# Routing from fp16 halves, first expert loads inside the attention's block, and states within quarters of 32 tokens

### What is the reference?

```python
# 1 conditioning
ctx    = causal_ema(x, tau_ctx)
gated  = x * sigmoid(concat([x, ctx]) @ Wg.T + bg)
mod    = 0.5 + sigmoid(gelu(x @ Wn1.T + bn1) @ Wn2.T + bn2)          # 32 values a token
traces = [causal_ema(gated * mod[..., d], tau[d]) for d in range(32)]
temporal = einsum('dbtc,dc->btc', traces, softmax(blend, axis=0))
out    = (gelu(x @ Wsoma.T + bsoma) * sigmoid(temporal @ Wtemp.T + btemp)) @ Wout.T
cond   = layer_norm(out) * gamma + beta
# 2 linear attention of 16 heads (phi = relu(. @ RF)), x = x + attention(cond)
# 3 per-language adapter and layer norm: y; router: scores = softmax(y @ router_w), top 2 of 8
# 4 experts: each expert takes its first 512 tokens for either choice, gelu(xe @ w1) @ w2,
#    times the score, added into out
```

### What does the change do?

Three changes in one. (a) The state at the end of a sub-block is summed over the tokens of its quarter of 32 tokens alone, so a group of 128 columns is a matmul over 64 rows, and two groups (quarters 0 and 3, then 1 and 2) go to the two row halves of TensorE. The last state of a quarter also carries on: the rows of `state_w` from 96 up hold it, ScalarE copies and scales it, GpSimd adds it once, and `outputs` waits for that.

```diff
-        def state(pe, i, b, k):
-            n = 4 * b + k
-            if n >= 2:
-                wait(pe, state_done, i, n - 1)
...
-            for q, (a, w) in enumerate(PASSES):
-                last = pe.matmul(states[n % 2][:], blk_h[:, b % 2, a, cols(k)], gated_h[:, b % 2, w, :],
-                                 start=(q == 0), stop=(q == 2))
-            last.then_inc(state_mm.sem, 1)
+        QUARTERS = ((0, 3), (1, 2))
+        carried = slice(3 * D, P)
+        def states_of(pe, i, b, pair):
+            for n in (4 * b + 2 * pair, 4 * b + 2 * pair + 1):
+                if n >= 2:
+                    wait(pe, state_done, i, n - 1)
...
+            for q, (a, w) in enumerate(PASSES):
+                for half, k in enumerate(QUARTERS[pair]):
+                    rows = slice(64 * half, 64 * half + 64)
+                    last = pe.matmul(states[half][:], blk_h[rows, b % 2, a, cols(k)], gated_h[rows, b % 2, w, :],
+                                     start=(q == 0), stop=(q == 2))
+                    if q == 2:
+                        last.then_inc(state_mm.sem, 1)
 
         def outputs(pe, i, b):
             wait(pe, state_done, i, 4 * b + 4)
+            wait(pe, carry_done, i, b + 1)
...
-                last = pe.matmul(y_bank[D * k:D * k + D, :], decay_out[:], state_w[:, k, :], start=True, stop=True)
+                rows = slice(0, 3 * D if k == 0 else P)
+                last = pe.matmul(y_bank[D * k:D * k + D, :], decay_out[rows, :], state_w[rows, k, :], start=True, stop=True)
...
+        def scalar_carry(act, i, b):
+            wait(act, state_done, i, 4 * b + 1)
+            act.activation(state_w[carried, 2, :], state_w[carried, 0, :], ACT.Copy)
+            act.activation(carry_w[carried, :], state_w[carried, 0, :], ACT.Copy,
+                           scale=decay_out[carried, D - 1:D]).then_inc(carry_copied.sem, 1)
...
-            dve.tensor_tensor(state_w[:, k, :], states[k % 2][:], blend_rows[:], ALU.mult).then_inc(state_done.sem, 1)
+        def blended(dve, k, rows, bank_of):
+            return dve.tensor_tensor(state_w[rows, k, :], bank_of[rows, :], blend_rows[rows, :], ALU.mult)
...
+                    if m == 3:
+                        wait(pool, carry_copied, i, s + 1)
+                        wait(pool, state_done, i, 4 * s + 2)
...
+                        pool.tensor_tensor(state_w[carried, 3, :], state_w[carried, 3, :], carry_w[carried, :],
+                                           ALU.add).then_inc(carry_done.sem, 1)
```

```diff
-            for c in range(CH):
-                last = pe.matmul(bank[5][:, 0:8], yt[:, c * P:c * P + P], wr[:, c, :], start=(c == 0), stop=(c == CH - 1))
+            for i, (c, (a, w)) in enumerate(itertools.product(range(CH), (*PASSES, (1, 1)))):
+                last = pe.matmul(bank[5][:, 0:8], yt[:, a, c * P:c * P + P], wr_h[:, c, w, :], start=(i == 0), stop=(i == 4 * CH - 1))
...
+            if C:
+                link(y_copied, C)
+                dve.tensor_tensor(yt[:, 1, :], bank[6][:], yt[:, 0, :], ALU.subtract).then_inc(yt_lo.sem, 1)
...
-                dve.tensor_reduce(neg_max, bank[5][:, 0:8], AX_X, ALU.max, negate=True).then_inc(max_done.sem, 1)
+                dve.tensor_reduce(top_raw[:], bank[5][:, 0:8], AX_X, ALU.max).then_inc(raw_done.sem, 1)
+                link(raw_done, C)
+                dve.tensor_scalar(neg_max, top_raw[:], -1.0 / WS, None, ALU.mult).then_inc(max_done.sem, 1)
```

```diff
                 setup_sync(sp)
                 run(sp, sync_slot)
+                wait(sp, k_mm, TRIPS - 1, 2 * G)
+                for c in range(4):
+                    sp.dma_start(start.stage[:, c, :], experts[0][c]).then_inc(start.stage_in[c].sem, 16)
+                for stored in slot_out:
+                    wait(sp, stored, TRIPS)
+                sp.dma_start(start.slot_sb[:], slots.rearrange("(p q k e) w -> p q k e w", q=G, k=2, e=EXPERTS)).then_inc(start.slots_in.sem, 16)
...
                 run(act, scalar_slot)
+                wait(act, v_mm, TRIPS - 1, 2 * G)
+                for i in range(2):
+                    start.weight_hi_plain(act, 0, i)
+                    start.weight_hi_sums(act, 0, i)
+                    start.weight_hi_last(act, 0, i)
+                act.activation(hf[:, 0:1], half_pow[:], ACT.Gelu_apprx_tanh)
...
                 run(dve, vector_slot)
+                wait(dve, kv_mm, TRIPS - 1, G)
+                for i in range(2):
+                    start.weight_sums(dve, 0, i)
+                    start.weight_lo_plain(dve, 0, i)
+                    start.weight_lo_rest(dve, 0, i)
...
                 run(pool, pool_slot)
-                for stored in (*sum_out, *tok_out, *slot_out):
+                for stored in (*tok_out, *slot_out):
                     wait(pool, stored, TRIPS)
+                wait(pool, start.slots_in, 1)
+                start.gathers(pool, tokens, 0, 0, 0)
+                for stored in sum_out:
+                    wait(pool, stored, TRIPS)
```

More of the change, by code:

```diff
@@ L88, in three_passes, with state_windows @@
     return last
+def state_windows():
+    first, end = np.zeros(NL, int), np.zeros(NL, int)
+    for k in range(4):
+        for j in range(3):
+            first[4 * k + j], end[4 * k + j] = D * k, D * k + L * (j + 1)
+    first[3::4], end[3::4] = (0, 0, 64, 64), (64, 32, 64, 96)
+    return first, end
 def constant_tables():
@@ L95, in constant_tables @@
     n_ctx = t[None, :] - s
-    n_blk = np.repeat(L * np.arange(NL) - 1, D)[None, :] - s
+    first, end = (np.repeat(v, D)[None, :] for v in state_windows())
+    n_blk, m_blk = end - 1 - s, (s >= first) & (s < end)
     p32 = (t // D)[:, None]
-    n_out = np.arange(D)[None, :] - L * p32 + 1
+    n_out = np.arange(D)[None, :] - L * ((p32 + 1) % 4) + 1
+    m_out = (n_out >= 1) & ((n_out <= L) | (p32 == 3))
     parts = {
@@ L456, in lag_products @@
             last.then_inc(lag_mm.sem, 1)
-        def state(pe, i, b, k):
-            n = 4 * b + k
-            if n >= 2:
-                wait(pe, state_done, i, n - 1)
[L462 to L466, removed]
+        QUARTERS = ((0, 3), (1, 2))
[4 more added lines that the diff above has]
+                    wait(pe, state_done, i, n - 1)
+                elif i == 0:
+                    wait(pe, ctx_lo, 1, n + 1)
+                else:
+                    wait(pe, zn_done, i - 1, 3 + n)
+            if pair == 0:
                 wait(pe, blk_lo, i, b + 1)
@@ L1004, in attention_phase @@
 def attention_phase(nc, table, cond_t, x, WqT, WkT, RF, Wv, Wo, b_out, ffn_bias, lang, A1, A2, rows3,
-                    router, out, tokens, slots):
+                    router, out, tokens, slots, start, experts):
     _, AT = constant_tables()
@@ L1020, in attention_phase @@
         bank = [ctx.enter_context(nc.psum_tensor(f"a_bank{i}", [P, 512], F32)) for i in range(8)]
[L1023 to L1026, removed]
+        w1_flat = start.w1[:].rearrange("p i s c h t -> p (i s c h t)")
+        w2_flat = start.w2[:].rearrange("p f h n -> p (f h n)")
+        quarter = CH * 2 * HD
+        wk = start.stage[:].rearrange("p c n -> p (c n)").bitcast(F16).rearrange("p (c h n) -> p c h n", c=CH, h=2)
+        wv, wq = (w1_flat[:, i * quarter:i * quarter + quarter].rearrange("p (c h n) -> p c h n", c=CH, h=2) for i in range(2))
+        wo = w1_flat[:, 2 * quarter:3 * quarter].rearrange("p (k h n) -> p k h n", k=HP, h=2)
         wr = sb("wr", [P, CH, 8])
[L1028 to L1031, removed]
+        wr_h = sb("wr_h", [P, CH, 2, 8], F16)
+        cst = sb("cst", [P, 20])
+        ident = start.ident[:]
+        expert, choice, cur_token, dump = cst[:, 0:16], cst[:, 16:18], cst[:, 18:19], cst[:, 19:20]
         before = sb("before", [P, P], F16)
@@ L1100, in attention_phase @@
         loads_a = (
-            (cst[:, P:P + 20], table[:, AT["expert"][0]:AT["dump"][1]]),
+            (cst[:], table[:, AT["expert"][0]:AT["dump"][1]]),
             (ident, table[:, AT["ident"][0]:AT["ident"][1]]),
@@ L1782, in _, with expert_phase @@
                 run(pool, pool_slot)
-                for stored in (*sum_out, *tok_out, *slot_out):
+                for stored in (*tok_out, *slot_out):
                     wait(pool, stored, TRIPS)
-def expert_phase(nc, table, tokens, slots, weights, out):
-    EXPERTS, FC, Q = 8, 16, 4
+                wait(pool, start.slots_in, 1)
+                start.gathers(pool, tokens, 0, 0, 0)
+                for stored in sum_out:
+                    wait(pool, stored, TRIPS)
+def expert_phase(nc, tokens, weights, out, start):
+    Q = 4
     PAIRS, H = FC // 2, GT // 2
-    _, AT = constant_tables()
     PASSES_ALL = 2 * EXPERTS
@@ L1806, in expert_phase @@
         chain, second, third = (bank[i][:, 0:H] for i in range(3))
[L1807 to L1812, removed]
+        stage, w1, w2, xg = start.stage, start.w1, start.w2, start.xg
+        stage_in, w_sums, w_hi, w_lo = start.stage_in, start.w_sums, start.w_hi, start.w_lo
```

(45 more changed lines are left out.)

184 lines of the change are left out of this document (120 added, 64 removed).

### What did one profiled run look like?

How to read it: one execution, slowest core, us unless ns; L and a number is a source line. 1 busy time by engine, 2 the same in 40 slices (tenths; PEclk the granted TensorE clock), 3 DMA queues, 4 the chain that set the end, 5 groups by cost and what they waited for, 6 DMA issues and landing times. The chain is left out here.

```text
span 2963.1 us, 50170 instructions
## 1 busy us (share of the span) xinstructions
PE 2827.5 (95%) x19668; PEld 1656.9 (56%) x19668; DVE 1879.4 (63%) x4159; ACT 1157.9 (39%) x2259; POOL 808.0 (27%) x887
## 2 busy tenths in 40 slices
PE   6999999997899999999998399999999999999998
PEld 3454555543555555555555266666666666666665
DVE  6566666665556556556556476767676767766663
ACT  6443334433433233323322244444444444444441
POOL 2444443333134325234334211111111111111100
PEclk9999999999999999999999599999999999999999
DMA  4001101000523223223222443435443444444431
GB/s 172 29 15 43 44 29 43 15 15 29 192 90 104 85 77 114 76 82 109 75 73 87 115 127 90 117 81 120 91 115 94 103 100 107 96 99 107 101 68 15
DMA packets 190572, 247.75 MB, mean 84 GB/s; under 512 B 132304, under 2 KB 133024, under 8 KB 185600
## 3 DMA queue, kind: packets, MB, share of 16 engines
q1 hardware_dynamic: 154368, 153.92, 17.7%
q0 software_dynamic: 26752, 73.83, 10.5%
q10 hardware_dynamic: 9216, 16.78, 1.5%
HBM read 175.24 MB, written 42.34 MB: 73 GB/s over the span
## 5 line engine op out<-in xcount | busy, mean ns | idle before, releaser
L2049 PE MATMUL e_bank<-e_w,e_hh 128*128 128x512 f16 x3072 | 725.5, 379 | 1.7 <-DVE e_ys L2145 1.4
L2003 PE MATMUL e_bank<-e_xs,e_w 128*128 128x256 f16 x5376 | 655.4, 274 | 49.1 <-DMA e_xs<-e_x_rows 40.5
L2003 PEld LDWEIGHTS e_bank<-e_xs,e_w 128*128 128x128 f16 x5376 | 526.7, 98 | 198.4 <-DMA e_xs<-e_x_rows 41.9
L2049 PEld LDWEIGHTS e_bank<-e_w,e_hh 128*128 128x128 f16 x3072 | 299.9, 98 | 285.0 <-DVE e_ys L2145 3.3
L2197 POOL COPY e_take<-e_slot_sb 128x4 int32<-128x4 int32 x16 | 3.8, 241 | 870.3 <-DVE e_x_rows L1985 866.2
L2133 DVE CAST e_hh<-e_hf 128x512 f16<-128x512 f32 x256 | 109.0, 426 | 152.1 <-ACT e_hf L2103 89.1
L887 POOL TENSOR_TENSOR c_acc<-c_acc,c_lagged 128x448 f32<-128x448 f32 (+6 forms) x224 | 170.9, 763 | 120.5 <-DVE c_lagged L783 105.3
L2135 DVE TENSOR_TENSOR e_hh<-e_hf,e_hh 128x512 f16<-128x512 f32 x256 | 177.3, 693 | 8.8
L86 PE MATMUL a_bank<-a_wk,a_ct 128*128 128x512 f16 x768 | 176.0, 379 | 0.0
L86 PE MATMUL a_bank<-a_wv,a_ct 128*128 128x512 f16 x768 | 175.9, 379 | 0.0
L86 PE MATMUL a_bank<-a_wo,a_ot 128*128 128x512 f16 x768 | 172.9, 382 | 0.7 <-DVE a_ot L1638 0.7
(11 more groups left out here) (274 smaller groups left out, 4793.4 us busy)
## 6 DMA issues: line engine op xcount, KB each, us to landing
e_stage<-in_experts_dram SPq DMA_DIRECT2D x128, 512.0 KB, 3.7
c_xt_in<-in_x_t_dram SPq DMA_DIRECT2D x8, 1024.0 KB, 7.6
c_x_in<-in_x_dram SPq DMA_DIRECT2D x8, 1024.0 KB, 4.8
cond_t<-c_prod_h SPq DMA_DIRECT2D x8, 1024.0 KB, 3.8
a_ct<-cond_t SPq DMA_DIRECT2D x32, 256.0 KB, 4.1
a_xr<-in_x_dram SPq DMA_DIRECT2D x32, 256.0 KB, 3.6
out_dram<-a_xo ACTq DMA_DIRECT2D x32, 256.0 KB, 2.0
tokens<-a_y ACTq DMA_DIRECT2D x32, 256.0 KB, 2.0
```

Of the source, the lines that this page charges most:

```text
L2003: last = pe.matmul(out, w1[:, j, a, c, w, :], xs[:, k, b, x, c, :], start=(start and n == 0), stop=(n == 5), skip_group_check=not start)
L2049: last = pe.matmul(bank[4 + q][:], hh[:, f % 4, a, q * P:q * P + P], w2[:, f, w, :], start=(f == 0 and i == 0), stop=(f == FC - 1 and i == 2))
```

### What were the times without the change?

| what | value |
|---|---|
| device time, median of 3 | 2962.78 us |
| the profiled execution's own time / its span | 2964.95 / 2963.1 us |
| TensorE busy | 2827.5 us, 95% |
| VectorE, ScalarE, GpSimd busy | 63%, 39%, 27% |
| 250 to 790 us (trips of part 1): TensorE, VectorE, GpSimd busy | 506.7, 328.3, 208.5 us of 540 |
| 830 to 1600 us (slots of the attention): TensorE, VectorE busy | 770.0, 462.5 us of 770 |
| 1636 to 1684 us (from the attention to the experts): TensorE busy, granted clock | 6.2 us of 48, 0.53 |

### Faster or slower?

Change in run time: -1.3%.

The changed kernel takes 2924.13 us (median of 4 runs, 2921.48 to 2928.71), the kernel before in the same session 2962.89 us (2960.73 to 2964.86). The ratio is 0.9871, with a 95% interval from 0.9854 to 0.9888: 38.8 us less. The profiled execution of the changed kernel, the longest of the four, took 2928.71 us with a span of 2926.9 us; TensorE is busy 2786.0 us of it (95%), VectorE 65%, ScalarE 41%, GpSimd 29%.

A forecast was written before the change was run, and what follows sets the result against it. The prediction took TensorE as the bound in the trips and the attention's slots. It summed 41.6 (states) - 2 (waits, GpSimd) - 1 (drain) + 3 (boundary), about 41 us, to 2921 us, range 2908 to 2942.

The forecast's parts named there:

- That TensorE is the bound in both stretches, so that its time counts in full.: In the trips and attention's slots: TensorE busy for all of 830 to 1600 us, so work taken off shortens the end.
- That 64-row matmuls in the two row halves run together.: In the state matmuls: halves side by side overlap, as the attention's 64-row matmuls at 19 ns each were taken to show.
- That half of the states' time goes, 41.6 us less 2.: In 32 blocks of 12 state matmuls, 83 us: full overlap saves 41.6 us, less 2 us for waits and GpSimd's work.
- The filler of 1.3 us that was to cover the second pair's wait: In the states' blocks: the second pair waits for both blends of the first, which the 1.3 us filler just covers.
- That 16 fp16 matmuls of 8 columns take as long as the 8 float32 ones.: In the slots' routing: 16 fp16 matmuls take 0.91 us, the 8 float32 ones 0.9 to 1.0 us; no gain, no loss.
- The 1 us to be lost in the drain: In the drain after the slots: the routing's extra VectorE steps cost about 1 us.
- That the table's read and the gathers stay on the chain and only start a little earlier.: At the boundary before the experts: read (4.58 us) and last gather (7.25 us) stay, started earlier with less traffic; 3 us gained.

The follow-up runs named there:

- the states' part alone: The kernel before with only the states' part (pairs over 64 rows, carried part on ScalarE and GpSimd), routing and experts' start as before: 2945.72 us, ratio 0.9937.
- the routing's alone: The kernel before with only the routing's part of the diff (fp16 halves, 16 matmuls of 8 columns): 2952.90 us, ratio 0.9959.

### Why was the prediction right in sum and wrong in its terms?

The time was forecast at 2921 us and measured at 2924.13 us, but from other terms: the states were to give 39.6 us and gave 18.2, the routing was to give nothing and gave 13.4, the experts' start was to give 3 us and gave about 8 (by difference; no run has it alone). That the 21.4 us that the states fell short were nearly made up by the other two is luck. The main cause of the gain is thus twofold, TensorE time taken out of part 1 and out of the attention's slots: with the states' part alone the kernel took 19.0 us less, with the routing's alone 11.9 us less.

**That TensorE is the bound in both stretches, so that its time counts in full.** Right in the slots: an attention slot took 21.04 us (1406.64 to 1427.68), where one of before took 21.50 (1436.78 to 1458.28), shorter by the 0.46 us that its routing matmuls lost (0.86 to 0.40 us). In the stretch from the first slot's products to the last slot's lie 29 of the 32 routings: 29 times 0.46 is 13.3 us, and the stretch became 13.4 us shorter. In the first seven trips it holds but for the carried part, and in the last trip it does not (both below).

**That 64-row matmuls in the two row halves run together.** Right, and it is what the states' gain is made of. With both quarters of a pair (the six matmuls of two state groups) put into one row half, a pair took 1.40 us instead of 0.76, and the kernel 2961.56 us. This is what the Trainium skill says under "TensorEngine Tiling (Array Packing)", section "Key Properties": tiles work independently. The trace agrees (0.76 us in two halves, 1.40 us in one).

**That half of the states' time goes, 41.6 us less 2.** This step failed; it is the term that was mis-sized. Three things are missing from it:

- TensorE loses 0.10 to 0.11 us at each change between 128- or 96-row and 64-row matmuls, four times in a block: of the 1.30 us that a block was to gain it keeps 0.88, which costs 11.9 us in the first seven trips. With all 128 rows, and every wait left in, the filler ahead of a pair (six matmuls of the gate, always of 128 rows) went back from 1.40 to 1.30 us; with four more changes in a block, a block became 0.59 us longer, of which 0.44 are the changes. The trace shows what comes late: the weights of the first 64-row matmul are loaded only as it starts (both at 328.00 us), where before they were loaded 0.21 us ahead of it (334.10 and 334.31 us); whether that is the whole price was not tried. The Trainium skill says in the same section, "Key Properties", that a change of tiling mode drains TensorE; it gives no price, the trace does. The price stood in the trace of before as well: twelve matmuls of 512 columns took 2.59 us from start to start ahead of 128-row transposes, and 2.68 us ahead of the attention's 64-row products.
- GpSimd's addition of the carried part covers only 32 rows, but takes 1.27 us, as long as its multiplication of 128 rows and 512 columns. With it GpSimd waits for only 0.34 us of a block of 10.2 us, and the block weights that it makes come late: the first pair follows its filler after 1.54 us, without the carried part after 1.40. Without the carried part (ScalarE's two copies left out too) the first seven trips are 24.5 us shorter than before, with it 21.2: 3.3 us.
- The last trip is bound by waits and became 3.0 us longer, where 5.2 us were to be gained. The filler of 1.3 us that was to cover the second pair's wait does so in the first seven trips; the last trip has no gate of a next trip to compute and none of this filler.

These make the difference: 11.9 + 3.3 + 8.2 is 23.4 us, and 41.6 less 23.4 is the measured 18.2.

The last trip in TensorE's timeline of the kernel after; the number in brackets is the idle time and who ended it:

```profile
638.24 1.47 PE L495 MATMUL c_bank<-c_gated_h,c_blk_h 64*128 64x512 f16 x6 [1.29 <-DVE c_state_w L822]
639.64 0.61 PE L472 MATMUL c_bank<-c_mod_st,c_lag_w 96*128 96x320 f16 x2
...
651.28 0.82 PE L495 MATMUL c_bank<-c_gated_h,c_blk_h 64*128 64x512 f16 x6 [0.44 <-DVE c_state_w L822]
...
669.90 0.82 PE L495 MATMUL c_bank<-c_gated_h,c_blk_h 64*128 64x512 f16 x6 [2.17 <-POOL c_blk_h L920]
```

The second pair needs both blends of the first, which came singly before, and waits 1.29 us for VectorE in the first block and 0.44 us in the second; the first pair of the last block waits 2.17 us for GpSimd's block weights. In the first block the granted clock is 0.70 over the block, against 0.85 before, and the six matmuls of the second pair take 1.40 us at the lower of TensorE's two levels, 1.2 GHz, after TensorE had stood idle for 2.38 and 1.29 us. Without the carried part the trip is 0.8 us shorter; with 128-row matmuls and the same waits it is 5.7 us longer than before. So most of the loss is put down to the waits in pairs and what the clock adds to them; how it divides between those two was not tried.

**That 16 fp16 matmuls of 8 columns take as long as the 8 float32 ones.** Wrong; this term was mis-sized by 13.4 us. The 1 us to be lost in the drain wasn't lost either: with the routing's part alone the drain was 0.2 us shorter. The forecast took 57 ns each from fp16 matmuls of 128 columns with like weights; the comparison row had sixteen times the columns, and with 8 columns they take 25 ns (16 in 0.40 us). The Trainium skill states a floor of about 60 cycles for a matmul, below which fewer columns save nothing ("TensorEngine Tiling (Array Packing)", section "Instruction Overhead"). The trace agrees: 25 ns are 60 cycles of 2.4 GHz.

**That the table's read and the gathers stay on the chain and only start a little earlier.** Right in kind, too small in size. They now lie ahead of the barrier between the two blocks, and the barrier waits for GpSimd, which issues the gathers: its drain ends at 1626.9 us, those of VectorE and ScalarE by 1619.4. Counted from the last count of the routing, the first gather starts 9.2 us earlier, since no barrier lies ahead of it any more and the table is there 1.9 us after its issue (4.58 before). The landing of the last gather (7.25 us before) now passes during GpSimd's drain, which ends 5.4 us behind the last gather's issue; before, this drain ended 6.1 us behind the issue of the last scatter, and all the rest followed. VectorE's sums start 8.4 us earlier and the first expert matmul 6.7 us. Behind that the DMA transposes took longer in this execution (10.18 us from the last issue to the landing, before 7.10). Four loads of weights go out just ahead of them in SyncE's queue, the last 1.7 us ahead; before there were six, the last 9.7 us ahead. Whether this nearness costs the rest was not tried, and between runs with the same code the stretch behind the first expert matmul differed by 6 us. Another 2.1 us came within the passes of the experts, in each run with this part and in none without it; in the kernel before TensorE waits 2.1 us for VectorE in the first pass (between 1696 and 1760 us), in the kernel after 0.6 us in the like stretch.

### What carries over to other kernels?

When matmuls of full height are cut into halves that run side by side, charge each change to and from 64 rows at the 0.1 us measured here and count the changes, not only the matmuls: four changes around two pairs took a third of the gain. Price an operation on GpSimd by its columns and not by its rows (32 and 128 rows of 512 columns took the same 1.27 us), and add it to that engine's work within the shortest block, not to its share of the span. For very small matmuls look for a row with as few columns: scaling from a wider one hid the second-largest gain of this change.

### What did the runs show that was not expected?

- The order in which the halves' matmuls are issued does not matter. With three matmuls for the lower half and then three for the upper, a pair took 0.77 us, as with alternating halves (0.76 us), and in the trace their starts come in twos; issued into one half, the same six took 1.40 us. The Trainium skill says that matmuls keep the program's order in start and end, without reordering ("TensorE: Matmul & The Clock Gate", section "The mechanism"). By that, the first matmul of the upper half could not start before the last of the lower, and a pair would take at least 5 x 0.217 us, 1.09 us (an estimate from the 0.217 us of a matmul before). The measurement differs, and it decides: here the two halves seem to take their matmuls apart from each other.
- An addition over 32 partitions and 512 columns on GpSimd takes 1.27 us, the same as its multiplication over 128 partitions and 512 columns (1.27 us). In the kernel before, its additions over 128 partitions took 0.35 us with 64 columns and 1.06 us with 448.
- Matmuls over 96 rows stand next to 128-row ones without a gap (lag products behind a filler: 1.29 us of filler, 329.49 to 330.78 us in the kernel after); of the two changes only that to and from 64 rows costs.
